# Attention core and projection of a two-layer tower: regrouped TensorE work in the core loop, loads issued ahead of stores in the projection

## What was changed

In the core loop, TensorE does all output units of a step directly after the scores, then the transposes of the probabilities. The products with V are done in steps 0, 2, 4 and 6 for two groups at once, from four buffers of transposed probabilities instead of two, and `s_pv` counts half as often. The low part of the next K is formed ahead of the reciprocal of the sums in step 6. Each half of the update waits for its own low part only. Output unit 12 moves from step 5 to step 6. The adapter transposes are spread over steps 0 to 7 of the first image, two each, and their weights are loaded during the projection. In the projection SyncE loads tile 1 before Wo, and tile i + 2 before the stores of tile i. (Left out below: changed signatures and where `d_a` is declared.)

```diff
@@ -565,19 +565,21 @@
                 load(0)
                 for t, name in ((cosr, "cosr"), (sinr, "sinr")):
                     sp.dma_start(t[:, :, :], d[name]).then_inc(d_c, 16)
+                sp.wait_ge(s_xn, 1)
+                load(1)
 
                 def body(i, more):
                     if more:
-                        sp.wait_ge(s_xn, i + 1)
-                        load(i + 1)
+                        sp.wait_ge(s_xn, i + 2)
+                        load(i + 2)
                     for m in range(3):
                         store(i, m)
 
                 load_wo(sp)
                 body(0, True)
-                with sp.Fori(1, NT - 1) as i:
-                    body(i, True)
-                body(NT - 1, False)
+                load_adapters(sp)
+                for i in range(1, NT):
+                    body(i, i + 2 < NT)
                 for m in range(3):
                     sp.wait_ge(d_st[m], 16 * NT)
 
@@ -780,11 +782,11 @@
         SCALE = 1.0 / math.sqrt(DH)
         EA = E + E * R
         mask = sb("mask", [P, T]); iota8 = sb("iota8", [P, E])
-        down = sb("down", [P, L]); route = sb("route", [E, L]); upr = sb("upr", [P, KC, E, R])
+        route = sb("route", [E, L])
         q = sb("q1", [P, 2, 512]); k = sb("k1", [P, 2, P]); vk = sb("vk", [P, 2, P])
         qhi = sb("qhi", [P, 2, 4, T], F32R); qlo = sb("qlo", [P, 2, 4, T], F32R)
         khi = sb("khi", [P, 2, 4, T], F32R); klo = sb("klo", [P, 2, 4, T], F32R)
-        mx = sb("mx", [P, 2, 4]); pr = sb("pr", [P, 2, 4, T]); pT = sb("pT", [P, 2, 4, T]); rsum = sb("rsum", [P, 2, 4])
+        mx = sb("mx", [P, 2, 4]); pr = sb("pr", [P, 2, 4, T]); pT = sb("pT", [P, 4, 4, T]); rsum = sb("rsum", [P, 2, 4])
         ohi = sb("ohi", [P, L], F32R); olo = sb("olo", [P, L], F32R)
         h0 = sb("h0", [P, L]); xn = sb("xn2", [P, L]); xT = sb("xT2", [P, KC, T])
         st = sb("st2", [P, 2, 6]); mv = sb("mv2", [P, 2]); ve = sb("ve3", [P, 1]); rs = sb("rs2", [P, 1]); nop = sb("nop2", [P, 4])
@@ -804,7 +806,7 @@
         s_wht = sem("s_wht"); s_whe = sem("s_whe"); s_up = sem("s_up"); s_out = sem("s_out2")
 
         UNITS = [(half, 4 * part + kk) for part in range(2) for half in range(2) for kk in range(4)]
-        AT = [0, 3, 5, 7, 8, 10, 13, 14, 16]
+        AT = [0, 3, 5, 7, 8, 10, 12, 14, 16]
         STEPS = C + 2
         LOOP = 3
 
@@ -852,12 +854,9 @@
                 load_qk(0, 0)
                 sp.dma_start(mask[:, :], d["mask"]).then_inc(d_c, 16)
                 sp.dma_start(iota8[:, :], d["iota_b"][:, 0:E]).then_inc(d_c, 16)
+                sp.dma_start(route[:, :], d["L0_ffn_route_w"]).then_inc(d_a, 16)
                 load_qk(0, 1)
                 load_v(0, 0)
-                sp.dma_start(down[:, :], d["L0_ffn_A"].rearrange("e r n -> (e r) n")).then_inc(d_a, 16)
-                sp.dma_start(route[:, :], d["L0_ffn_route_w"]).then_inc(d_a, 16)
-                for kc in range(KC):
-                    sp.dma_start(upr[:, kc, :, :], d["L0_ffn_Bw"][:, kc * P:(kc + 1) * P, :].rearrange("e o r -> o e r")).then_inc(d_a, 16)
                 sp.wait_ge(s_tk, 1)
                 load_qk(1, 0)
 
@@ -870,13 +869,13 @@
                         wait(sp, s_res, i, 2, -2)
                         load_h(i - 1)
                     if z.core:
-                        wait(sp, s_pv, i, NG, 0)
+                        wait(sp, s_pv, i, 4, 0)
                         load_v(i, 1)
                     if z.ahead2:
                         sp.wait_ge(s_tk, 2 * i + 3)
                         load_qk(i + 2, 0)
                     if z.ahead:
-                        sp.wait_ge(s_pv, NG * i + 4)
+                        sp.wait_ge(s_pv, 4 * i + 2)
                         load_v(i + 1, 0)
 
                 steps(sp, body)
@@ -993,6 +992,8 @@
                     for s in range(NG):
                         if z.core:
                             maxima(i, s)
+                        if s == 6 and z.ahead:
+                            low_k(i + 1, 0, 0)
                         if z.has(s, 1):
                             sums(i, s)
                         if s == 0 and z.lora:
@@ -1009,8 +1010,6 @@
                             choose(i)
                         if s == 5 and z.ahead:
                             low_q(i + 1, 0, 1)
-                        if s == 6 and z.ahead:
-                            low_k(i + 1, 0, 0)
                         if s == 6 and z.wo:
                             residual(i - 1, 0)
                         if s == 7 and z.core:
@@ -1030,9 +1029,9 @@
 
                 def adapters(s):
 
-                    if s == 4:
+                    if s == 0:
                         pe.wait_ge(d_a, 16 * (2 + KC))
-                    for n in range(4 * s - 16, 4 * s - 12):
+                    for n in range(2 * s, 2 * s + 2):
                         kc, bank = n % KC, B_O + n % 2
                         if n >= 2:
                             pe.wait_ge(s_sev, n - 1)
@@ -1072,15 +1071,16 @@
                     last.then_inc(s_pt, 1)
 
                 def values(i, s):
-                    n, g = i * NG + s - 3, (s - 3) % NG
-                    if g % 4 == 0:
-                        pe.wait_ge(d_v[g // 4], 16 * i + (0 if s < 3 else 16))
-                        wait(pe, s_olo, i, 2, g // 4)
-                    pe.wait_ge(s_pte, n + 1)
-                    cols = slice((g % 4) * T, (g % 4 + 1) * T)
-                    for jj in range(4):
-                        rows = slice(32 * jj, 32 * jj + 32)
-                        last = M(ps[rows, B_PV, cols], vk[:, g // 4, rows], pT[:, (s - 3) % 2, jj, :], start=True, stop=True)
+                    half = (s // 4 + 1) % 2
+                    if s % 4 == 0:
+                        pe.wait_ge(d_v[half], 16 * i + (16 if s else 0))
+                        wait(pe, s_olo, i, 2, 0 if s else -1)
+                    pe.wait_ge(s_pte, NG * i + s - 2)
+                    for n in range(s - 4, s - 2):
+                        cols = slice((n % 4) * T, (n % 4 + 1) * T)
+                        for jj in range(4):
+                            rows = slice(32 * jj, 32 * jj + 32)
+                            last = M(ps[rows, B_PV, cols], vk[:, half, rows], pT[:, n % 4, jj, :], start=True, stop=True)
                     last.then_inc(s_pv, 1)
 
                 def output(i, units):
@@ -1125,10 +1125,9 @@
 
                 def update(i, ahead):
                     pe.wait_ge(s_whe, i - 1)
-                    if ahead:
-                        pe.wait_ge(s_ql, 2 * i + 3)
-                        pe.wait_ge(s_kl, 2 * i + 3)
                     for half in range(2):
+                        if ahead:
+                            pe.wait_ge((s_ql, s_kl)[half], 2 * i + 3)
                         M(ps[:, B_X + 1 - half, :], whT[:, :], up[:, half * 512:half * 512 + 512], start=True, stop=True).then_inc(s_up, 1)
 
                 def body(z):
@@ -1137,17 +1136,12 @@
                         units = list(range(AT[s], AT[s + 1])) if z.wo else []
                         if z.core:
                             scores(i, s)
-                        output(i, units[:1])
+                        output(i, units)
                         if z.has(s, 2):
                             probsT(i, s)
-                        output(i, units[1:2])
-                        late = (s - 3) % 4 == 0
-                        if z.has(s, 3) and not late:
+                        if s % 2 == 0 and z.has(s, 4):
                             values(i, s)
-                        output(i, units[2:])
-                        if z.has(s, 3) and late:
-                            values(i, s)
-                        if z.first and s >= 4:
+                        if z.first:
                             adapters(s)
                         if s == 0 and z.core:
                             wait(pe, s_out, i, 2, -4)
@@ -1203,7 +1197,7 @@
 
                 def high_output(i, half):
 
-                    act.wait_ge(s_pv, NG * i + 4 * half + 4)
+                    act.wait_ge(s_pv, 4 * i + 2 * half + 2)
                     if half:
                         wait(act, s_wo, i, 2, 0)
                     else:
@@ -1223,8 +1217,8 @@
                 def evict_pT(i, s):
                     n = i * NG + s - 2
                     act.wait_ge(s_pt, n + 1)
-                    wait(act, s_pv, i, NG, s - 3)
-                    A(pT[:, s % 2, :, :].rearrange("p j t -> p (j t)"), ps[:, B_PT, :], ACT.Copy).then_inc(s_pte, 1)
+                    wait(act, s_pv, i, 4, s // 2 - 2)
+                    A(pT[:, (s - 2) % 4, :, :].rearrange("p j t -> p (j t)"), ps[:, B_PT, :], ACT.Copy).then_inc(s_pte, 1)
 
                 def exps(i, g):
                     act.wait_ge(s_mx, i * NG + g + 1)
@@ -1237,7 +1231,7 @@
                 def body(z):
                     i = z.i
                     for s in range(NG):
-                        if z.first and s > 4:
+                        if z.first and s > 0:
```

(18 more changed lines are left out.)

## The program it belongs to

```python
h = _L0_tok_ref(...)                                   # state-space kernel, [16, 128, 1024]
r = _layernorm(h)
q, k, v = r @ Wq, r @ Wk, r @ Wv                       # rotary embedding on q and k
att = einsum('bhgqd,bhkd->bhgqk', q, k) / sqrt(32)     # masked below the diagonal
h = h + (softmax(att) @ v).reshape(B, T, 1024) @ Wo
x = _layernorm(h)
logits = x @ route_w.T                                 # 8 experts, the best one is taken
h = h + (one_hot(best) * top * (x @ A.T)) @ Bw         # rank 16
h = h + autocorrelation(_layernorm(h))
h = h + dense_and_adapters(_layernorm(h))
```

## Where the time went without the edit

| | before |
|---|---|
| time, median of 3 runs | 1487.67 us (1484.24 to 1488.51) |
| the profiled execution: time, span | 1490.87 us, 1489.0 us |
| TensorE busy, whole span | 1244.1 us (84%) |
| TensorE busy, projection, 300 to 500 us | 92.41 and 93.28 of 100 us |
| TensorE busy, core loop, 640 to 960 us | 146.02 and 144.93 of 160 us |
| VectorE busy, core loop, 640 to 960 us | 107.78 and 105.84 of 160 us |
| TensorE clock granted in these stretches | 1.00 |

### Its profile

The page is one execution under the profiler, slowest core; times in us unless marked ns, Lnnn a source line. Parts: engine busy times, 40 slices in busy tenths (PEclk is TensorE's granted clock), DMA queues, the critical chain, the costliest instruction groups (busy, mean ns, idle before and its releaser), DMA issues. The chain is left out here.

```text
span 1489.0 us, 21038 instructions
## 1 busy us (share of the span) xinstructions
PE 1244.1 (84%) x6459; PEld 909.7 (61%) x6459; DVE 886.9 (60%) x1793; ACT 552.2 (37%) x1756; POOL 491.8 (33%) x524
## 2 busy tenths in 40 slices
PE   1278748999999868998999999998848999399998
PEld 1136546777777646666666666666623445288887
DVE  7979963444433345666666666666566664645452
ACT  3376530111000056666666666666312222210000
POOL 5516732222222222222222222222157652422221
PEclk8668769999999969999999999999958889699999
DMA  4138882112211131111111111110040000011111
GB/s 95 42 101 238 260 197 66 71 70 70 70 70 70 64 81 37 52 45 35 35 35 44 37 35 35 52 44 19 15 155 1 0 1 1 14 43 42 42 42 57
DMA packets 87424, 92.57 MB, mean 62 GB/s; under 512 B 27466, under 2 KB 63436, under 8 KB 87252
## 3 DMA queue, kind: packets, MB, share of 16 engines
q1 hardware_dynamic: 87380, 92.04, 20.3%
HBM read 58.47 MB, written 33.55 MB: 62 GB/s over the span
## 5 line engine op out<-in xcount | busy, mean ns | idle before, releaser
L893 POOL TENSOR_TENSOR pr<-pr,rsum 128x512 f32<-128x512 f32 x128 | 133.1, 1040 | 372.6 <-DVE rsum L926 372.6
L919 DVE TENSOR_TENSOR ps<-ps,mask 128x512 f32<-128x512 f32 x128 | 89.6, 700 | 173.8 <-PE ps L1064 173.2
L1233 ACT ACTIVATE pr<-ps,mx 128x128 f32<-128x128 f32 x512 | 181.0, 376 | 16.3 <-DVE mx L921 16.3
L714 PE MATMUL ps<-whi,xhi 128*128 128x512 f32 x384 | 152.3, 397 | 1.4 <-DVE xlo L638 1.4
L716 PE MATMUL ps<-whi,xlo 128*128 128x512 f32 x384 | 150.5, 392 | 0.0
L715 PE MATMUL ps<-wlo,xhi 128*128 128x512 f32 x384 | 150.5, 392 | 0.0
L1227 ACT ACTIVATE pT<-ps 128x512 f32<-128x512 f32 x128 | 77.0, 602 | 145.0 <-PE ps L1071 145.0
L745 ACT ACTIVATE xhi<-ps 128x512 fp32r<-128x512 f32 x32 | 19.2, 599 | 264.2 <-PE ps L716 256.8
L1096 PE MATMUL ps<-wohi,ohi 128*128 128x512 f32 x256 | 112.6, 440 | 0.0
L1233 ACT ACTIVATION_READ_ACCUMULATOR pr<-ps,mx 128x1 f32 x512 | 111.4, 218 | 0.0
L603 POOL TENSOR_TENSOR qkv<-qkv,rp 128x512 f32<-128x512 f32 (+1 forms) x48 | 60.2, 1254 | 130.5 <-DVE rp L659 130.5
(11 more groups left out here) (277 smaller groups left out, 2752.0 us busy)
## 6 DMA issues: line engine op xcount, KB each, us to landing
qkv_out<-qkv SPq DMA_DIRECT2D x48, 256.0 KB, 2.0
s4d_out<-X SPq DMA_DIRECT2D x16, 512.0 KB, 3.5
x<-s4d_out SPq DMA_DIRECT2D x16, 512.0 KB, 3.6
q<-qkv_out SPq DMA_DIRECT2D x32, 256.0 KB, 2.5
h<-s4d_out SPq DMA_DIRECT2D x16, 512.0 KB, 4.0
out<-work SPq DMA_DIRECT2D x16, 512.0 KB, 2.6
basis<-in_basis SPq DMA_DIRECT2D x8, 512.0 KB, 3.3
wb<-in_L_ffn_W_base SPq DMA_DIRECT2D x16, 256.0 KB
```

The lines of the kernel that those rows point to most:

```text
L714: M(out, xhi[:, k, :], whi[:, k, n], start=(k == 0), stop=False)
L893: G.tensor_tensor(tile, tile, rsum[:, (s - 1) % 2, :].unsqueeze(2).to_broadcast([P, 4, T]), ALU.mult).then_inc(s_pn, 1)
L919: V.tensor_tensor(tile, tile, mask[:, :].unsqueeze(1).to_broadcast([P, 4, T]), ALU.subtract).then_inc(s_msk, 1)
L1233: last = A(pr[:, g % 2, j, :], ps[:, B_S + g % 2, j * T:(j + 1) * T], ACT.Exp, bias=mx[:, g % 2, j:j + 1], scale=-1.0, accum_out=rsum[:, g ...
```

## A guess before measuring

The prediction took TensorE to bound both stages, so only its idle time and switches could go: projection 21 + loop waits 31 + switches 14 + first image 3 = 69 us, giving 1419 us, range 1397 to 1440 us.

## Measured

New time over old: 0.9465, so faster.

The changed kernel takes 1405.47 us (median, 1405.02 to 1407.84) against 1485.95 us of the kernel before in runs beside it (1481.48 to 1488.51): ratio 0.9465, 95% interval 0.9437 to 0.9492, 80.5 us less. The profiled executions are 85.1 us apart (spans 1489.0 and 1403.9 us).

What follows compares the result with a forecast made beforehand.

Steps and rivals of the forecast that it cites:

- Projection: Projection stage: loading tiles ahead of stores and of Wo removes TensorE's waits before the transposes; 21 us in sum.
- the main term: Projection: with the load ahead of the stores, TensorE's wait before each tile's transposes goes; 14 x 1.32 = 18 us.
- The projection's small terms: Projection: tile 1 not queued behind Wo, 4 us; first tile, perhaps 2 us; adapter loads may put 3 us back.
- Core loop's waits: Core loop: most of 41 us of TensorE waits removed, 8 us back before the routing product; 31 us left.
- Switches: Core loop: fewer TensorE switches between kinds of matmul save an estimated 0.9 us an image, 14 us.
- First image: First image of the core loop: adapter transposes spread out and loaded early gain about 3 us.
- A term of 0 us: Code behind the core stage, not changed: the forecast's sum had no entry for it.
- The slower end: Core loop: late exponentials let ScalarE and VectorE set each step; 0.3 us over 128 steps, 38 us, about 1500 us; slower 0.03.

## Afterwards

### Why the prediction was right, and where its terms were off

The prediction said 1419 us, 69 us less, in a range of 1397 to 1440 us; measured were 1405.47 us, 80.5 us less. Its reading of the cause was right in the main: TensorE bounds both stages, and the change takes out its waits and some of its switches. The main causes of the outcome are two. In the core loop an image takes 30.20 us instead of 33.5 us (45 to 47 us in all), with TensorE's idle time down from 3.0 to 0.84 us an image. And in the projection a tile takes 17.2 us instead of 18.7 us (25 us in all).

- **Projection, forecast 21 us, measured 25.0 us.** The prediction said that a tile's load is issued late, after stores that wait for the rotation, and that TensorE waits for it. That was right: the load has 13.9 us ahead of its use instead of 3.7 us, and the kernel before with the new order of loads alone took 1460.15 us (1487.20 us beside it), its core stage beginning 25.2 us earlier. Mis-sized was the main term, 14 waits of 1.32 us before the transposes of a tile, 18 us: tiles 3 to 16 came 22.2 us nearer together. Of these, 13 gained 1.5 us each. Their wait is drawn too short: successive split passes start 0.23 us apart, but each row is 0.39 us long, so the last one reaches 0.16 us into the gap. The Trainium skill's page "Perfetto Trace Analysis", section "Tensor Engine Instruction (MATMUL, LD_WEIGHTS)", says that TensorE's end times are estimated; these overlapping rows agree. The third tile gained 2.6 us: some 1.1 us of wait (0.90 us drawn) and 1.5 us of clock. Behind a wait of 4.94 us the kernel before began its second tile at a granted clock of 0.58 (mean of 4 us); behind 2.15 us the changed one begins it at 1.00. The prediction left that out.
- **The projection's small terms, forecast 3 us, measured 2.8 us, by luck.** The prediction counted 4 us for the second tile's load, which no longer queues behind Wo, 2 us for the first tile, and 3 us lost again to the adapter loads. The second tile came 2.8 us sooner behind the first; the first gained nothing (its wait is 14.15 us in both), and the adapter loads cost nothing (the fourth tile comes 17.2 us after the third).
- **Core loop's waits, forecast 31 us.** The prediction took 41 us of TensorE's waits, before the products with V (for the low part of the output) and before the update (for the low part of K), let about 2 us of them stay, and had 8 us come back as a wait before the routing product. Both waits went. In the kernel before, with only the low part of K formed early, the update's waits split and output unit 12 moved, an image takes 1.35 us less (1465.66 us). Coming back were 0.80 us an image at the routing product (11.9 us, not 8), and some 0.3 us inside the update, where its second half still waits for the low part of K; that one was not foreseen. Net the waits gave 2.0 us an image, 28 us in 14 images (14, since the first and last images gain less than 3.28 us: the core stage gained 47 us without the adapters' part).
- **Switches, forecast 0.9 us an image, 14 us.** Products for one group a step cost 0.53 us behind the transposes, for two groups 0.75 us, so four runs fewer give 1.24 us an image, 17 us in 14. The source was also named too widely: the prediction spoke of fewer switches in general, and putting the output units in one run gives nothing. With the transposes between the units again, the kernel took 1402.83 us, 0.33 us an image less. With one group of products a step and the units still in one run it took 1440.86 us, 1.9 us an image more.
- **Waits and switches are not two sums.** With two runs of products put back, but the products of steps 3 and 7 still one step later, the kernel took 1407.53 us and an image the same 30.2 us: their 0.62 us came out of the waits for the evicted input and for the low part of K. Adding them up came out nearly right (45 us forecast, 14 x 3.28 = 46 us measured) by luck, because the waits' term was too large by about as much as the switches' was too small.
- **First image, forecast 3 us, measured 5.0 us.** With the adapter transposes back in steps 4 to 7 and their loads at the head of the core stage, the first images took 5.0 us longer: 2.3 us of TensorE's idle time, and 2.7 us in which the same 487 matmuls were busy longer, at a mean granted clock of 0.86 instead of 0.90. Whether the clock follows from the change is not shown.
- **A term of 0 us was missing.** Behind the core stage the profiled executions differ by 8.7 us in unchanged code. The same matmuls of a window of 150 us were busy 133.3 us at a mean granted clock of 0.90 in two kernels and 124.3 us at 0.93 in three, the changed one among them, with three between. So the difference lies in the clock and not in the work; why the clock differed stays open. In the medians the term must be less than 8.7 us, since the profiles already show 76.4 us (-0.5 + 25.0 + 11.3 + 38.7 + 1.9) ahead of that stage, and the medians are 80.5 us apart.
- **The slower end** supposed that ScalarE and VectorE would set each step once all units stood ahead of the transposes. They do set two points of an image (the evicted input and the low part of K), but at 1.1 us an image, not 0.3 us in each of eight steps.

### What to carry to other kernels

Put an order's waits where their producer is done: nearly all of the loop's gain came with doing the products of two steps one step later (1.9 us an image) and a low part one place earlier (1.35 us), and no work was taken away. Small products in a tiling of their own are best given in one run, but what that saves is waited away again where another engine's result is due soon after; so look for the next wait behind the saving before adding it up. And issue a load as soon as its buffer is free, ahead of stores that wait for results.

### What was not expected of the hardware

Going from full-width transposes to 32-column products and back costs 0.31 us a run, more than the products of one group do in it (0.75 - 0.53 = 0.22 us). The same 409 matmuls of an unchanged stage were busy 124.3 or 133.3 us, by where the granted clock fell in it: in the kernel before and in the changed one with the adapters as before to 133.3 us, in the changed one and in the kernel before with the early low part of K to 124.34 us. And a wait of 4.94 us before a tile of the projection was followed by 4 us at a mean granted clock of 0.58, in which TensorE lost 1.5 us more; after 2.15 us of waiting the clock was 1.00.
